# Decoder layer on eight cores: prologue with token tiles, early warming products, last feed-forward chunk packed

### What does this kernel compute?

```python
# x (64, 64, 256), ctx (64, 64, 128), pos (64, 64, 2); ln: layer norm over the last axis
# 1. state-space block: 48 heads of 64, state 128, causal convolution of 4 taps
xn = x * rsqrt(mean(x * x) + 1e-5) * norm_w
z, xc, B, C, dt = split(xn @ in_proj_w.T, [3072, 6144, 6272, 6400])
xc = silu(conv_b + conv4(xc, conv_w, conv_state))
dt = softplus(dt + dt_bias)
h[t] = exp(-exp(A_log) * dt[t]) * h[t-1] + B[t] * xc[t]
y[t] = C[t] . h[t] + D_param * xc[t]
y = y * rsqrt(mean(y * y) + 1e-5) * inner_norm_w * silu(z)
x1 = ln(x + (x + y @ out_proj_w.T))
# 2. cross attention, 32 heads of 8, rotary phases from pos, k and v = split(ctx @ Wkv)
x2 = ln(x1 + softmax(rope(x1 @ Wq) . rope(k) / sqrt(8)) . v @ Wout + bout)
# 3. feed-forward, 704 hidden rows; each weight is (integer - 128) * scale of its row
out = ln(x2 + (silu(x2 @ Wgate.T) * (x2 @ Wup.T)) @ Wdown.T)
```

### What was edited?

The host lays tokens and context out by partition. The tokens are loaded as four tiles, alternating between the queues of SyncE and ScalarE, and squared one by one as they land. Context, key weights and reset mask move to SyncE's queue, and the order of loads there changes; the convolution parameters are loaded into a tile of their own, with the edge products in another. ScalarE scales two of the four token tiles, VectorE the other two. The phase arithmetic runs after the scalings, on both angles at once (6 instructions instead of 10), and the mask copy later still. TensorE runs 16 warming products of a constant tile that GpSimd fills first, ahead of its wait for the identity. In the feed-forward, the last chunk has its 64 gate rows and 64 up rows in one weight tile of 128 columns; its low part goes into the free 64 partitions of the high part's tile, beside a second copy of the down rows. Down products run three chunks behind, with a ring of four.

```diff
-H_RING = 3
+H_RING = 4
+LATE = 3
+BY_DVE = 2
+WARM = 16
+FULL = HID // P
+TAIL = HID - FULL * P
...
+        def of_chunk(i):
+            return slice(0 if i % HC < FULL else P - TAIL, P)
...
-            x_tiles = d["x"].rearrange("(t p) d -> p t d", p=P)
-            sp.dma_start(xa[:, 0:2], x_tiles[:, 0:2]).then_inc(s["x_in"], 16)
+            x_tiles = d["x"].rearrange("p (t d) -> p t d", d=D)
+            for t in (0, 2):
+                sp.dma_start(xa[:, t], x_tiles[:, t]).then_inc(s[f"x_in{t}"], 16)
+            sp.dma_start(ident[:], d["k_ident"]).then_inc(s["id_in"], 16)
             sp.dma_start(pos_s[:], d["pos"]).then_inc(s["pos_in"], 16)
-            sp.dma_start(ident[:], d["k_ident"]).then_inc(s["id_in"], 16)
+            sp.dma_start(norm_c[:], d["norm_w"]).then_inc(s["norm_in"], 16)
             load_wx(0)
-            sp.dma_start(norm_c[:], d["norm_w"]).then_inc(s["norm_in"], 16)
-            for dst, src in ((raw_less, "k_less"), (raw_eye, "k_eye")):
-                sp.dma_start(dst[:], d[src]).then_inc(s["mask_in"], 16)
-            sp.dma_start(par[:, :, 0:C_EDGE], d["chan_par"]).then_inc(s["par_in"], 16)
             load_wx(1)
+            sp.dma_start(raw_eye[:], d["k_eye"]).then_inc(s["eye_in"], 16)
             load_wx(2)
+            sp.dma_start(par[:], d["chan_par"]).then_inc(s["par_in"], 16)
+            sp.dma_start(reset[:], d["k_reset"]).then_inc(s["reset_in"], 16)
+            sp.dma_start(cin[:], d["ctx"].rearrange("p (t d) -> p t d", d=CTX)).then_inc(s["ctx_in"], 16)
+            sp.dma_start(raw_less[:], d["k_less"]).then_inc(s["mask_in"], 16)
+            sp.dma_start(wkv[:], d["x_wkv"]).then_inc(s["ctx_in"], 16)
...
             def keep_clock(into, n):
                 for _ in range(n):
-                    pe.matmul(into[:, 0:P], ident[:], ident[:], start=True, stop=True)
+                    pe.matmul(into[:, 0:P], less_mean[:], less_mean[:], start=True, stop=True)
...
+            pe.wait_ge(s["fill"], 1)
+            keep_clock(bank[5], WARM)
             pe.wait_ge(s["id_in"], 16)
-            keep_clock(bank[5], 8)
             for t in range(TILES):
-                pe.wait_ge(s["xs"], t + 1)
+                if t < BY_DVE:
+                    pe.wait_ge(s["xs"], t + 1)
+                else:
+                    pe.wait_ge(s["xs_act"], t - BY_DVE + 1)
...
-                for u in range(2):
+                for u, lo in enumerate((c * P, (FULL + c) * P) if c < FULL else (2 * FULL * P,)):
                     parts = []
                     for kt in range(KT):
-                        parts += three(wh[:, kt, u, c * P:c * P + n], wl[:, kt, u, c * P:c * P + n], x2h[:, kt, ts], x2l[:, kt, ts])
+                        parts += three(wh[:, kt, lo:lo + P], wl[:, kt, lo:lo + P], x2h[:, kt, ts], x2l[:, kt, ts])
...
+                    if c < FULL:
+                        parts = three(hid_h[:, x, ts], hid_l[:, x, ts], wd_h[:, c], wd_l[:, c])
+                    else:
+                        parts = [(hid_h[:, x, ts], wd_h[:, c]), (hid_h[:, x, ts], wd_l[:, c])]
...
-            down(0)
-            for i in range(3, STEPS):
+            for i in range(LATE, STEPS):
                 gate_up(i)
                 if i == X2_AT:
                     x2_to_channels(1)
-                down(i - 2)
-            down(STEPS - 2)
-            down(STEPS - 1)
+                down(i - LATE)
+            for i in range(STEPS - LATE, STEPS):
+                down(i)
...
-            act.wait_ge(s["x_in"], 32)
+            act.preload_act_table_set(LN_EXP)
             for t in range(TILES):
+                act.wait_ge(s[f"x_in{t}"], 16)
                 act.activation(squares[:, t], xa[:, t], ACT.Square,
                                accum_out=ss[:, t:t + 1]).then_inc(s["squared"], 1)
...
+            act.wait_ge(s["pow"], 1)
+            for t in range(BY_DVE, TILES):
+                act.activation(xs[:, t], xa[:, t], ACT.Copy, scale=rstd[:, t:t + 1]).then_inc(s["xs_act"], 1)
...
-            dve.wait_ge(s["pos_in"], 16)
-            trig_step(dve.tensor_tensor(ang[:].rearrange("p t (a f) -> p (t a) f", f=2),
...
-            for a in (ang, red):
-                trig_step(dve.tensor_scalar(turns[:], a[:], 1.0 / PI2, ROUND, ALU.mult, ALU.add))
-                trig_step(dve.tensor_scalar(turns[:], turns[:], -ROUND, None, ALU.add))
-                for part in (PI2_HI, PI2_LO):
-                    trig_step(dve.scalar_tensor_tensor(a[:], turns[:], -part, a[:], ALU.mult, ALU.add))
             dve.wait_ge(s["squared"], TILES)
             dve.tensor_scalar(rstd[:], ss[:], 1.0 / D, RMS_EPS, ALU.mult, ALU.add).then_inc(s["mean_sq"], 1)
             dve.wait_ge(s["pow"], 1)
-            for t in range(TILES):
+            for t in range(BY_DVE):
                 dve.tensor_scalar(xs[:, t], xa[:, t], rstd[:, t:t + 1], None, ALU.mult).then_inc(s["xs"], 1)
-            dve.wait_ge(s["mask_in"], 16 * 2)
-            dve.tensor_copy(dmv[:].rearrange("r i h c -> r i (h c)"), spread(raw_less[:], 1, BATCH)).then_inc(s["mask"], 1)
+            turns = bank[7][:, 0:2 * TILES * 4].rearrange("p (a t f) -> p a t f", a=2, f=4)
+            dve.wait_ge(s["pos_in"], 16)
...
+            trig_step(dve.tensor_scalar(turns, ang[:], 1.0 / PI2, ROUND, ALU.mult, ALU.add))
+            trig_step(dve.tensor_scalar(turns, turns, -ROUND, None, ALU.add))
+            for part in (PI2_HI, PI2_LO):
+                trig_step(dve.scalar_tensor_tensor(ang[:], turns, -part, ang[:], ALU.mult, ALU.add))
...
+            pool.memset(less_mean[:], -1.0 / D).then_inc(s["fill"], 1)
             pool.memset(mhalf[:], -0.5).then_inc(s["fill"], 1)
             pool.memset(ones[:], 1.0).then_inc(s["fill"], 1)
-            pool.memset(less_mean[:], -1.0 / D).then_inc(s["fill"], 1)
```

More of the change, by code:

```diff
@@ L46 @@
 BATCH_AT = 1
-C_W, C_CB, C_IW, C_CS, C_EDGE, C_N = 0, 4, 5, 6, 9, 12
+C_W, C_CB, C_IW, C_CS, C_N = 0, 4, 5, 6, 9
+BY_DVE = 2
 PRE = 3
@@ L65 @@
 ROUND = 12582912.0
+TRIG = 6
+WARM = 16
 HID = 704
@@ L75 @@
 XW_STEP, FW_STEP = 1, 2
-SIZES = [min(P, HID - c * P) for c in range(HC)]
+FULL = HID // P
+TAIL = HID - FULL * P
+assert 2 * TAIL == P and HC == FULL + 1
 def spread(ap, axis, n):
@@ L138, in program @@
         pos_s = sb("pos_s", [P, 2 * TILES + 2])
[L139 to L141 removed]
+        ang = sb("ang", [P, 2, TILES, 4])
         trig = sb("trig", [P, 3, TILES, 4])
@@ L177, in program @@
         par = sb("par", [P, PAIRS, C_N])
+        edges = sb("edges", [P, PAIRS, TAPS - 1])
         dd = sb("dd", [P, BATCH, 2, S])
@@ L189, in program @@
         bo = sb("bo", [P, D])
-        raw = sb("raw", [P, KT, 2, HID], I32)
+        raw = sb("raw", [P, KT, 2 * HID], I32)
         raw_d = sb("raw_d", [P, HC, D], I32)
@@ L194, in program @@
         sd = sb("sd", [P, D])
-        wh = sb("wh", [P, KT, 2, HID], F32R)
-        wl = sb("wl", [P, KT, 2, HID], F32R)
+        wh = sb("wh", [P, KT, 2 * HID], F32R)
+        wl = sb("wl", [P, KT, 2 * HID], F32R)
         wd_h = sb("wd_h", [P, HC, D], F32R)
@@ L278, in v_c, with piece @@
             return v_first[:, t] if t < 2 else v_rest[:, t - 2]
+        def piece(u):
+            return slice(u * HID, (u + 1) * HID)
+        def of_chunk(i):
+            return slice(0 if i % HC < FULL else P - TAIL, P)
         def diff_bank(k):
@@ L311, in load_mov @@
                 if j == 0:
-                    sp.wait_ge(s["mask"], 1)
+                    sp.wait_ge(s["mask"], 2)
                 else:
@@ L582, in _ @@
             pe.wait_ge(s["ctx_sb"], 1)
+            pe.wait_ge(s["trig_d"], TRIG)
             for t in range(TILES):
@@ L709, in gate_up @@
                 ts = slice(half * HALF, (half + 1) * HALF)
-                for u in range(2):
+                for u, lo in enumerate((c * P, (FULL + c) * P) if c < FULL else (2 * FULL * P,)):
                     parts = []
                     for kt in range(KT):
-                        parts += three(wh[:, kt, u, c * P:c * P + n], wl[:, kt, u, c * P:c * P + n], x2h[:, kt, ts], x2l[:, kt, ts])
-                    last = products(gu_banks[i % 2][0:n, u * HALF:(u + 1) * HALF], parts)
+                        parts += three(wh[:, kt, lo:lo + P], wl[:, kt, lo:lo + P], x2h[:, kt, ts], x2l[:, kt, ts])
+                    last = products(gu_banks[i % 2][:, u * HALF:(u + 1) * HALF], parts)
                 last.then_inc(s["p_gu"], 1)
@@ L731, in down @@
                     ts = slice(t * P, (t + 1) * P)
-                    for j, (lhs, rhs) in enumerate(three(hid_h[0:n, x, ts], hid_l[0:n, x, ts], wd_h[0:n, c], wd_l[0:n, c])):
+                    if c < FULL:
+                        parts = three(hid_h[:, x, ts], hid_l[:, x, ts], wd_h[:, c], wd_l[:, c])
+                    else:
+                        parts = [(hid_h[:, x, ts], wd_h[:, c]), (hid_h[:, x, ts], wd_l[:, c])]
+                    for j, (lhs, rhs) in enumerate(parts):
```

(77 more changed lines are left out.)

32 lines of the change are left out of this document (13 added, 19 removed).

### Where does the old version spend its time?

How to read it: one execution, slowest core, us unless ns; L and a number is a source line. 1 busy time by engine, 2 the same in 40 slices (tenths; PEclk the granted TensorE clock), 3 DMA queues, 4 the chain that set the end, 5 groups by cost and what they waited for, 6 DMA issues and landing times.

```text
span 269.9 us, 6173 instructions; the slowest of 8 cores (264.5 to 269.9 us)
## 1 busy us (share of the span) xinstructions
PE 251.6 (93%) x2289; PEld 206.3 (76%) x2289; DVE 208.2 (77%) x365; ACT 160.3 (59%) x318; POOL 177.4 (66%) x181
## 2 busy tenths in 40 slices
PE   0799899999999999999999999999988999999993
PEld 0778666888877888888888888877856787889992
DVE  1587987899779965898699989995599969456374
ACT  4267877744685478656955595444337688634330
POOL 2676983699959971999299949997346893400011
PEclk9999999998899889999999999999999889999999
DMA  6952696865547373333343322300000000000002
GB/s 165 196 153 53 145 170 154 224 153 148 170 123 161 111 189 111 107 111 122 99 111 106 115 68 95 84 22 0 1 2 0 2 2 2 4 0 4 0 0 78
DMA packets 22407, 24.02 MB, mean 89 GB/s; under 512 B 6962, under 2 KB 19606, under 8 KB 22378
## 3 DMA queue, kind: packets, MB, share of 16 engines
q1 hardware_dynamic: 20874, 22.29, 32.4%
q10 hardware_dynamic: 1504, 1.35, 1.7%
HBM read 22.80 MB, written 0.82 MB: 88 GB/s over the span
## 4 chain that ended last, share of the span: by engine, by line
PE 80%; DVE 11%; ACT 2%; issue 2%; DMA 2%; POOL 1%; SPq 0%; POOLq 0%; DVEq 0%
PE psum L420 38%; PE psum L531 14%; PE psum L510 5%; PE psum L483 3%; PE psum L784 3%; PE psum L733 3%; PE psum L769 2%; DMA ident<-k_ident 2%; PE psum L756 2%; PE psum L802 2%; PE psum L429 1%; DVE raw_d L1237 1%; PE psum L466 1%; DVE mx L1350 1%; DVE acc L1211 1%
## 5 line engine op out<-in xcount | busy, mean ns | idle before, releaser
L1211 DVE SCALAR_TENSOR_TENSOR acc<-psum,par,acc 128x504 f32<-128x504 f32 (+2 forms) x72 | 52.7, 732 | 9.6 <-ACT acc L903 6.2
L531 PE MATMUL psum<-wo_raw,yz 128*128 128x256 f32 x192 | 47.1, 389 | 0.0
L531 PEld LDWEIGHTS psum<-wo_raw,yz 128*128 128x128 f32 x192 | 36.7, 195 | 5.4
L420 PE MATMUL psum<-xh,zh 128*128 128x512 f32 x96 | 38.6, 443 | 0.7 <-DVE yz L1261 0.7
L420 PE MATMUL psum<-xh,wx 128*128 128x512 f32 x96 | 36.6, 422 | 0.0
L1482 POOL TENSOR_TENSOR wx<-wx_raw,wx 128x256 fp32r<-128x256 f32 x24 | 18.1, 758 | 27.8 <-ACT wx L881 27.7
L1506 POOL TENSOR_TENSOR e_sb<-e_sb,gd 128x512 f32<-128x512 f32 x24 | 33.4, 1391 | 1.8
L1478 POOL TENSOR_TENSOR rl<-rl,mhalf 128x1 f32<-128x1 f32 (+2 forms) x9 | 5.5, 617 | 41.1 <-DVE rl L1309 41.1
L1498 POOL TENSOR_TENSOR gd<-g_sb,dd 128x512 f32<-128x512 f32 x24 | 31.4, 1308 | 0.5
L1569 POOL TENSOR_TENSOR ssq<-ssq,sq 128x512 f32<-128x512 f32 x22 | 31.0, 1409 | 0.5 <-ACT sq L980 0.5
L984 ACT ACTIVATE psum<-psum 128x512 f32<-128x512 f32 x24 | 14.0, 582 | 23.4 <-PE psum L420 23.4
(11 more groups left out here) (199 smaller groups left out, 616.5 us busy)
## 6 DMA issues: line engine op xcount, KB each, us to landing
eb<-ec_rows SPq DMA_DIRECT2D x24, 256.0 KB, 4.4
zr_raw<-zr SPq DMA_DIRECT2D x24, 192.0 KB, 4.0
wx_raw<-wx SPq DMA_DIRECT2D x24, 128.0 KB, 4.2
wo_raw<-wo SPq DMA_DIRECT2D x24, 128.0 KB, 2.3
raw_d<-f_wd SPq DMA_DIRECT2D x3, 256.0 KB, 2.9
raw<-f_wg SPq DMA_DIRECT2D x2, 352.0 KB, 3.5
raw<-f_wu SPq DMA_DIRECT2D x2, 352.0 KB, 4.7
out<-xo SPq DMA_DIRECT2D x4, 128.0 KB, 1.9
```

Source lines behind the costliest of these rows:

```text
L420: last = pe.matmul(into, lhs, rhs, start=i == 0, stop=i == len(parts) - 1)
L531: last = pe.matmul(b_o[t // 2][:, t % 2 * D:(t % 2 + 1) * D], yz[:, k % 2, t * P:(t + 1) * P], wo_raw[:, k % O_RAW], start=k == 0 and t % ...
L1211: dve.scalar_tensor_tensor(a3[:, :, j:S], x3[:, :, 0:S - j], par[:, k, TAPS - 1 - j:TAPS - j], a3[:, :, j:S], ALU.mult, ALU.add).then_inc( ...
```

### How fast was the old version?

| | |
|---|---|
| median of 3 runs | 269.44 us (268.71 to 269.98) |
| the profiled execution | 271.71 us, span of its slowest core 269.9 us |
| spans of the cores | 264.5 to 269.9 us |
| granted TensorE clock of the cores | 0.971 to 0.997; the two slowest, cores 6 and 7, 0.971 and 0.974 |
| TensorE matmul busy | 251.6 us, 93% |
| VectorE, ScalarE, GpSimd busy | 77%, 59%, 66% |
| chain that ended last, by engine | PE 80%, DVE 11%, ACT 2%, DMA 2% |
| DMA, 0 to 5 and 5 to 10 us | share 0.55 and 0.99 of 16 engines |

### Did it help?

The edit saved 1.1% of the run time.

The changed kernel took 266.14 us (265.27 to 267.31, four runs) against 269.48 us before: a ratio of 0.9885, with a 95% interval of 0.985 to 0.992, or 3.3 us less. That lies inside the predicted range and 2 us above the predicted 264.1.

The account below looks back on a forecast made before the run. TensorE was taken to bound the kernel almost from end to end (busy 93% of the span). 269.4 less 3.4 at the start and 1.9 at the end gave 264.1 us, range 261.8 to 267.3.

Parts of the forecast that it names:

- the warming, not the data, set the old start: Prologue: eight warming products, 3.78 us, ended at 11.58 us, while scaled tokens were complete at 10.33.
- The start: Prologue: 3.3 us from earlier warming and tokens, 0.7 from faster transposes, less 0.6 for VectorE's first taps: 3.4 us.
- the scaled tokens ready near 8.3 us: Prologue: later phase arithmetic and scalings shared by two engines (0.7 instead of 1.32 us) bring scaled tokens near 8.3.
- the transposes at half their time: Prologue: eight token transposes at 0.11 instead of 0.20 us each, giving 0.7 us more.
- The end: Last feed-forward chunk: packing removes six of twelve and two of six products, 0.70 + 0.24 us per half, 1.9 in all.
- wholly on the chain: Feed-forward end: all 1.9 us of products removed by packing was claimed as time saved on the chain that ended last.
- the deeper ring: Feed-forward: the deeper ring was claimed to remove no wait worth counting.
- The loop between: Between start and end: the loop was claimed to stay unchanged.
- The strongest way to the other side: Start: SyncE's longer queue delays first taps, holding TensorE 3 us; early work costs clock, about 2 us: 271 us; slower 0.04.

### Why was the prediction right, and where it promised too much?

**The main cause.** The kernel became 3.3 us faster (269.48 to 266.14) mainly because TensorE starts its transposes of the tokens 3.7 us earlier: at 7.6 to 8.5 us, against 10.6 to 12.6 before. Two parts of the change had to meet for that. The warming products (dummy products that only raise TensorE's clock) no longer stand between the arrival of the identity matrix and the transposes, and the scaled tokens are ready earlier.

The first part is shown by a run. With the warming put back behind the identity, and all the rest of the change left in, the transposes started at 10.8 to 11.7 us, and the first scan product, which marks the end of the prologue, came at a mean of 32.6 us, against 30.4 in the changed kernel and 33.0 before. So 2.2 of the 2.6 us that the start gained went again. The kernel took 267.7 us, a ratio of 0.9949 to the kernel before (0.9906 to 0.9992), against 0.9885 (0.985 to 0.992) with the warming in front; these two intervals just overlap. Taken out altogether, the warming products left the time where it was: 265.9 us, a ratio of 0.9884. What helped was where the warming is not, and hardly that there is any.

The second part was not taken back by itself, but the rows of the kernel before bound it. The prediction said that the warming, not the data, set the old start. On core 6, whose rows it read, that is so: tokens complete at 10.33 us, transposes from 11.38 on. On cores 1, 2, 5 and 7 the tokens came only 0.04 to 0.3 us before the transposes. Core 2 before, the scaling and the transposes:

```profile
11.16 1.32 DVE L1160 TENSOR_SCALAR xs<-xa,rstd 128x256 f32<-128x256 f32 x4 [1.14 <-POOL rstd L1478]
12.52 1.25 PE L542 MATMUL psum<-ident,xs 128*128 128x128 f32 x8
```

In the mean of the eight cores the tokens were complete at 11.4 us and the transposes ended at 13.3; now they end at 9.1. With the warming moved and the old loads kept, the transposes could not have ended before some 11.7 us (an estimate: the tokens' 11.4 and two transposes), so by itself the moved warming could give about 1.6 of these 4.2 us, and the rest needed the earlier tokens as well.

**The start, forecast 3.4 us: reached on five cores, not on the others.** The prediction had the scaled tokens ready near 8.3 us and the transposes at half their time. They started at 7.6 to 8.5 us and took 1.06 to 1.09 us; before they took 1.04 to 1.92, so on two cores there was nothing to gain in their pace. On the five cores without a loss of clock the first scan came 3.4 us earlier (29.5 against 33.0). The step that failed was to carry the transposes' gain straight on to the products behind them. ScalarE does its work in order and had the load of the first convolution weights to wait for (until 10.1 to 10.6 us on cores 2 and 4), on cores 0 and 6 GpSimd's low part of the small weights came last, and TensorE idled 1.1 to 2.6 us. On cores 0, 4 and 6 the granted clock then fell from 1.00 to 0.50. Their gain was 1.2 us (31.7), and the mean 2.6. Taking the weights' load out of the way did not mend it: with ScalarE's token split put ahead of their rounding, the first scan came at a mean of 30.3 us and the kernel took 266.0 us, since VectorE's taps, behind GpSimd's edge products, then held TensorE by 1.18 us (core 0). With the idle stretches filled by ten more dummy products no core lost its clock, the first scan came at a mean of 29.8 us, and the kernel took 264.9 us (a ratio of 0.9855, 0.9795 to 0.9914, which overlaps that of the changed kernel: the clock is shown, the gain in time only likely).

The Trainium skill, TensorE: Matmul & The Clock Gate, Part 1, section What's actually happening, says that the throttled state is the default and that activity releases the throttle. This case agrees: all eight cores had idled and three of them fell to 0.50, and with the idle stretches filled all eight stayed at 1.00.

**The end, forecast 1.9 us: measured 1.05.** The prediction counted the products that packing removes, 0.70 + 0.24 us per half, as time saved "wholly on the chain". That step failed. In the first half the next gate and up product waits for the second half's tokens, which come down a chain of ScalarE and VectorE. The chain that ended last in the changed kernel, core 2:

```profile
243.23 0.59 ACT x2h L1100
243.82 0.02 issue
243.84 0.70 DVE x2l L1430
244.55 0.04 issue
244.59 1.68 PE psum L437 x12
```

From the fifth to the seventh gate and up product it was 4.80 us on core 1 before, and is 4.43 to 4.45 us on all cores now: 0.36 us came through, of 0.70. From there to the end it was 15.85 us and is 15.16: 0.69 us came through, though the packed products count 0.24 + 0.94 there. The greater distance put a pair of down products (0.71 us) into this stretch, behind the wait for VectorE's hidden rows, which it had filled, so that this wait shows 0.96 us of idle TensorE instead of 0.24. Against that the old 64-row down products had cost more than their count: 0.91 us in the chain and not the 0.71 that the prediction read off another chunk's row, and with the gate and up products on both sides 3.95 us on core 1, where 128-row chunks take 3.55. Two chunks behind again, the idle was 0.23 us, but the last two down products waited for their own hidden rows and lost as much, and the stretch from the last attention output to the end stayed at 23.7 us (24.8 before). The feed-forward part of the change alone, in the kernel before, gave 23.7 us too, and 268.1 against 268.9 us in time, a ratio of 0.9976 (0.9936 to 1.0017). No run separates the deeper ring, so the forecast that it removes no wait worth counting was not put to the test.

**The loop between, forecast unchanged:** right. From the first scan to the last attention output it took 202.4 and 203.2 us before on the two cores with a granted clock of 1.00 throughout, and takes 202.2 to 203.5 on the five such cores now.

**The strongest way to the other side** was lost clock and late loads on the longer queue, 271 us. Both came, in small, and in another place: the wait for the weights opened the hole, and core 4 had its first scan 3.7 us later than the cores without a drop (33.3 against 29.5), 1.3 us by its later first product and the rest by slow products. But the drop struck three cores of eight, 0, 4 and 6, and the two whose clock of 0.971 and 0.974 the rival built on, 6 and 7, read 0.993 and 0.998 in the changed kernel. Their low clock of before was a dip to some 0.9 between 60 and 120 us of that execution. The slowest core sets the time. The fastest and slowest core lie 4.1 us apart in the mean of the changed kernel's runs, 2.9 without warming, and 2.7 with the idle stretches filled (3.2 to 3.5 before).

**What stays open.** The drops have no clean bound in idle time. Over the three profiled kernels with 16 early warming products, eight of 24 cores fell; they had idled 2.6 to 4.5 us in two pieces, the others 1.2 to 2.95. And 3.4 us of earlier start plus 1.05 at the end would be 4.4 us on an undisturbed core. The rest of the way to 3.3 us is the slowest core's lower clock, which differs from run to run; it need not be the clock at the start. In the changed kernel's profile the slowest core, 2, kept its clock there and lost some 2 to 3.5 us by a dip between 180 and 235 us. Early warming with the old loads was not run.

### What carries over to other kernels?

Work that only warms TensorE belongs ahead of the first thing that it waits for, made of a constant that an engine fills in the first microsecond, never between an arrival and its use. It pays only if what stands behind it is early too. If it ends before the real work is there and steady, it can be worth nothing: see on all cores whether the clock lasts until the first products, and fill the holes or take the warming out. When products are removed, look for the next wait on another engine within the same stretch; it sets how much comes through, and moving fillers between waits gains nothing when both ends are bound.

### What did the runs show of the hardware?

The granted clock column reads 1.00 from 0 us on, even where the products run at half pace. With no warming the column shows 1.00 throughout the first 30 us on all cores, while the eight transposes take 1.94 us instead of 1.06 and 512 columns 0.43 us instead of 0.23. At the start the products' own pace is the better clock. The same section of that page of the Trainium skill, TensorE: Matmul & The Clock Gate, gives the idle state as 1.2 GHz, half of 2.4, and the two paces agree with it.

The drop came with real work between the idle stretches. On core 4 TensorE idled 2.23 us, ran eight transposes, idled 2.30 us, and had lost its clock. It kept half pace for some 5.6 us after it was busy again (11.77 to 17.4 us): 2.3 us of waiting cost about as much again in slow products (2.5 us, an estimate from 0.43 and 0.23 us per 512 columns). On core 6 it idled 1.12 and 1.49 us, ran at full pace for 1.8 us, and only then fell.

One of GpSimd's small edge products (128x24) took 1.98 us on core 4 of the changed kernel, from 15.41 us on, while VectorE cast a tile of 68x3072 (15.11 to 16.94 us); the others took 0.25 to 0.58 us. VectorE's first taps wait for these products on five of the eight cores.
